# Cross attention of a Perceiver: VectorE's maxima ahead of the reciprocal of the pair before

### Which function is being tuned?

```python
q = query @ Wq + bq                       # query: layernorm of x, 16 x 64 x 256
k, v = split(context @ Wkv + bkv)         # context: 16 x 1024 x 256
scores = einsum('bhid,bhjd->bhij', q, k) * hd ** -0.5
scores = scores + bias_and_mask           # a mask in layer 0; a bias row and a padding mask in layer 1
attn = softmax(scores)                    # over 1024 keys
out = einsum('bhij,bhjd->bhid', attn, v) @ Wout + bout
```

### What was edited?

In every step VectorE takes the maxima of pair n first, and then the reciprocal of pair n-1. The copy of a weighed half (steps 2 and 6), which stood between the two, now stands ahead of both. Semaphores and their counts are as they were.

```diff
             def body(b, par):
                 for n in range(8):
-                    if n:
-                        invert(b, n - 1)
-                    elif not is_first(b):
-                        invert(b - 1, 7)
                     if n == 6:
                         copy_out(b, 0)
                     if n == 2 and not is_first(b):
                         copy_out(b - 1, 1)
                     maxima(b, par, n)
+                    if n:
+                        invert(b, n - 1)
+                    elif not is_first(b):
+                        invert(b - 1, 7)
                     two_before(copy_turn, b, n)
                     taken_at(b, par, n, rest_key, lambda b, par, piece: None)
             batches(dve, body)
```

### What did one profiled run look like?

One profiled execution on the slowest core, in us unless ns is written; L12 is line 12 of the kernel. 1 busy time (PEld: TensorE's weight loads), 2 busy tenths in 40 slices (PEclk: granted clock), 3 DMA queues, 4 the chain that ended last, 5 costly groups with the idle time before them and its releaser, 6 DMA issues. The chain is left out here.

```text
span 1446.6 us, 34710 instructions
## 1 busy us (share of the span) xinstructions
PE 1265.4 (87%) x12182; PEld 1057.4 (73%) x12182; DVE 970.5 (67%) x1993; ACT 761.0 (53%) x1374; POOL 641.6 (44%) x576
## 2 busy tenths in 40 slices
PE   4899999999998787389965999999999997866687
PEld 2788888888886565378853888888888886545454
DVE  5577777777776555454425677777777775765696
ACT  2577777777775111021222777777777774232221
POOL 4456656566553132052314456566566653235000
PEclk9999999999999875579986999999999998968799
DMA  5877787777763431534536777777767762001000
GB/s 186 197 203 178 184 206 175 194 183 183 200 148 75 63 30 34 185 94 171 180 116 200 193 197 179 194 178 184 204 176 196 191 153 51 28 1 63 0 15 15
DMA packets 108371, 202.63 MB, mean 140 GB/s; under 512 B 43645, under 2 KB 65182, under 8 KB 108032
## 3 DMA queue, kind: packets, MB, share of 16 engines
q1 hardware_dynamic: 106752, 197.64, 53.4%
q0 software_dynamic: 1536, 3.88, 0.9%
HBM read 90.42 MB, written 12.78 MB: 71 GB/s over the span
## 5 line engine op out<-in xcount | busy, mean ns | idle before, releaser
L647 POOL TENSOR_SCALAR cross_prob<-cross_prob,cross_inverse 128x1024 f32<-128x1024 f32 x256 | 287.8, 1124 | 361.0 <-DVE cross_inverse L480 361.0
L583 ACT ACTIVATE cross_prob<-cross_negated,cross_negmax 128x1024 f32<-128x1024 f32 x256 | 294.9, 1152 | 131.4 <-DVE cross_negmax L472 130.9
L472 DVE CUSTOM_DVE_ANT_0 cross_negated<-cross_scores,cross_bias 128x1024 f32<-128x1024 f32 x256 | 313.5, 1225 | 30.1 <-PE cross_scores L381 12.5
L394 PE MATMUL cross_turn<-ident,cross_prob 128*128 128x128 f32 x2048 | 270.8, 275 | 11.8 <-POOL cross_prob L647 10.9
L394 PEld LDWEIGHTS cross_turn<-ident,cross_prob 128*128 128x128 f32 x2048 | 240.9, 142 | 50.9 <-POOL cross_prob L647 14.5
L592 ACT COPY cross_probT<-cross_turn 128x512 f32<-128x512 f32 x256 | 149.3, 583 | 66.2 <-PE cross_turn L394 65.1
L488 DVE COPY cross_probT<-cross_turn 128x512 f32<-128x512 f32 x256 | 175.6, 686 | 5.3 <-PE cross_turn L394 5.3
L629 POOL TENSOR_TENSOR cross_ctx_lo<-cross_raw,cross_ctx_hi 128x512 fp32r<-128x512 f32 x128 | 166.9, 1308 | 15.9 <-ACT cross_ctx_hi L561 15.9
L381 PE MATMUL cross_scores<-cross_keys,cross_qbd 96*128 96x512 f32 x512 | 168.4, 410 | 2.4 <-DMA cross_keys<-cross_key_hi 2.4
L327 PE MATMUL cross_out<-cross_wv_hi,cross_ctx_lo 128*128 128x256 f32 x496 | 150.4, 303 | 0.0
L329 PE MATMUL cross_out<-cross_wv_hi,cross_ctx_hi 128*128 128x256 f32 x496 | 139.7, 282 | 0.0
(11 more groups left out here) (236 smaller groups left out, 2009.8 us busy)
## 6 DMA issues: line engine op xcount, KB each, us to landing
cross_keys<-cross_key_hi SPq DMA_DIRECT2D x512, 128.0 KB, 2.4
cross_raw<-in_ctxT SPq DMA_DIRECT2D x32, 1024.0 KB, 5.7
cross_keys<-cross_key_lo SPq DMA_DIRECT2D x256, 128.0 KB, 2.4
cross_bias<-bias_rows SPq DMA_DIRECT2D x32, 512.0 KB, 3.7
up_sb<-in_moe_w SPq DMA_DIRECT2D x8, 1024.0 KB, 9.6
down_sb<-in_moe_w SPq DMA_DIRECT2D x8, 1024.0 KB, 11.8
cross_stacked_q<-q_rows SPq DMA_DIRECT2D x96, 64.0 KB, 2.1
q_rows<-cross_negated SPq DMA_DIRECT2D x8, 256.0 KB, 2.3
```

What stands on the lines that cost most here:

```text
L394: last = pe.transpose(ps_t[part][:, k * P:(k + 1) * P], prob[n % 2][:, kt * P:(kt + 1) * P], ident)
L472: dve.tensor_tensor_reduce(negated[n % 2][:, :], ps_s[n % 2][:, :], bias_sb[par][:, :], -1.0, 3.0e38, ALU.add, ALU.min, negmax[:, n % 2:n ...
L583: act.activation(prob[n % 2][:, :], negated[n % 2][:, :], ACT.Exp, bias=negmax[:, n % 2:n % 2 + 1], scale=-1.0, accum_out=total[:, n % 2:n ...
L647: pool.tensor_scalar(prob[n % 2][:, :], prob[n % 2][:, :], inverse[:, n % 2:n % 2 + 1], 1.0, ALU.mult, ALU.mult).then_inc(prob_ready, 1)
```

### How long did it take before?

| what | value |
|---|---|
| median of 3 runs | 1445.81 us (1445.78 to 1448.63) |
| the profiled execution | 1448.41 us, span 1446.6 us |
| TensorE busy | 1265.4 us (87%) |
| VectorE busy | 970.5 us (67%) |
| ScalarE busy | 761.0 us (53%) |
| GpSimd busy | 641.6 us (44%) |

### What happened to the run time?

The kernel now needs 2.8% more time.

The changed kernel takes 1488.47 us (median of 4 runs, 1484.51 to 1490.74), the kernel before 1447.07 us in the same series: a ratio of 1.0283, 95% interval [1.0257, 1.0309]. The profiled execution took 1490.74 us, its span is 1488.9 us, 42.3 us more than the span before.

What follows compares the result with a forecast made beforehand. The prediction took TensorE to bound both cross loops. 54 us lost in full half batches, less some 10 us returned in the last batches, was written as net about 43 us slower: 1488 us, range 1455 to 1512.

Steps and rivals of the forecast that it cites:

- 54 us lost in the full half batches: Both cross loops: about 0.9 us lost per half batch, over some 60 full half batches, 54 us.
- some 10 us returned in the last batches: Last batch of each loop, where TensorE has no projections: the broken ring can return some 10 us.
- TensorE bounds the cross loops: Both cross loops: TensorE is busy for all of a 100 us stretch; VectorE has a quarter of it idle.
- a reciprocal behind them delays GpSimd's division: For one pair: the reciprocal ends at 255.40 instead of 254.14 us, the division at 256.70, against a load at 256.25.
- two late loads in a half batch: Transposes in full half batches: two late steps in four, 0.45 us late, or 0.47 us behind a weighing step.
- the step that was mis-sized: TensorE issues in order, so projections behind a late transpose wait too; lateness of 0.45 or 0.47 us counted as lost.
- the price that was too high: Full half batches: two late steps in four cost TensorE about 0.9 us per half batch.
- the ring: VectorE's maxima of pair n wait for the reciprocal of pair n-1 and so its exponentials on ScalarE; breaking it: some 10 us.
- The rival: Projections and weighing leave slack, the division ends in time; only last batches and small gaps count: about 1436 us; faster 0.10.

### Why was the prediction right, and which of its terms were off?

The forecast was 1488 us and the measured time is 1488.47 us. The direction and the mechanism were right; that the sum met the time within 1 us is luck. The forecast was 54 us lost in the full half batches less some 10 us returned in the last batches, which is 44 and not the 43 written. In the profiled executions the full halves cost 42.0 us, the last ones returned 2.2 us, and 2.5 us lie elsewhere: two terms that were off by 12 and 8 us, in opposite directions.

**The main cause.** The prediction said that TensorE bounds the cross loops and doesn't wait for VectorE's maxima, so that starting them earlier buys little, while a reciprocal behind them delays GpSimd's division and with it the transposes. That is what happened: the loads of the transposes stood idle for the division for 83.0 us instead of 14.5 us, and a full half batch (four pairs) grew from 13.11 to 13.86 us on average. With the division released by the exponentials instead (normalization left out), and VectorE's new order kept, the half batch was back at 13.11 us and the kernel took 1439.48 us, against 1448.64 us for the kernel before beside it. With only the copy of the weighed half moved ahead of the reciprocal, it took 1448.04 us. So it is the maxima ahead of the reciprocal, and only by way of the division.

**How late a load is.** The prediction expected two late loads in a half batch, by 0.45 and 0.47 us. Before, a load of the transposes began 0.24 us after its step's scores. In the changed kernel the load at 255.68 us, whose scores began at 254.99, was 0.45 us late; the next two of that half were late by 0.21 and 0.42 us. In the half behind it two were late, by 0.46 and 0.80 us.

**What a late load costs: the step that was mis-sized.** The prediction counted all of the 0.45 us as TensorE's time, twice in a half batch. But the load is due before the engine needs it: before the change, load and first matmul of the transposes began at 253.51 and 253.74 us, 0.23 us apart, while the scores were still running; in a late step both begin together (255.68). So 0.45 us cost 0.27 us (a step of 3.01 us instead of 2.74): 0.22 us beyond the head start, and 0.05 us by which the eight matmuls took longer (1.09 us instead of 1.04, their ends modelled). The other late loads fit the same sum: the one late by 0.21 us, less than the head start, cost only 0.04 us (2.82 us instead of 2.78), the one late by 0.80 us cost 0.62 us (3.40 instead of 2.78). The Trainium skill says in TensorE: Matmul & The Clock Gate, Step-by-step: what each phase is for, that the engine can pull weight loads ahead of running matmuls; the trace agrees by these 0.23 us.

**What was missed: GpSimd's list.** In every second half a division found GpSimd still at two other operations, of 1.03 and 1.29 us, which stand in its list behind the division before. The reciprocal was ready at 270.78 us and the division began at 271.56; its transposes' load was 0.80 us late, and that step grew by 0.62 us (2.78 to 3.40). With one of the two operations a step earlier the kernel took 1477.43 us, 11 us less than the changed kernel, 9.0 of them in the full halves. The Trainium skill calls GpSimd strictly first-in, first-out in each of its Q7 cores (TensorE: Matmul & The Clock Gate, Architectural detail: the array is 16× 32×32, not 1× 128×128). This case agrees: the ready division stood 0.78 us behind the other work. The missed list makes up for a part of the price that was too high: halves of 13.67 and 14.05 us are 0.56 and 0.94 us above 13.11, 0.75 on average, where 0.9 was forecast, and 56 full halves make 42 us instead of 54.

**What the last batches return.** The prediction gave some 10 us to the ring that the change breaks there: maxima that wait for the reciprocal of the pair before, and so for its exponentials. The last three halves of the loops returned 1.96 and 0.22 us. In the last half of each loop TensorE's granted clock was 0.73 before; after, it was 1.00 in the first loop and 0.73 in the second, so the 0.22 us is the return at the same clock. The ring was broken, but each division now waits for the next maxima, and the transposes of the last batch for the division. With the division released by the exponentials these halves took 31.9 us at a clock of 1.00, and with the old order and the same release 34.75 us where the clock was 1.00 as well. So without the new wait, and at the same clock, the broken ring is worth 2.9 us in a loop, 5.7 in both. Against the kernel before, these halves were 9.4 us shorter in both loops; that comes near the estimate of 10, but the rest of it goes with the clock, and no run shows whether VectorE's order has a part in that.

**The rival** in the prediction, that the projections and the weighing leave the division enough slack, falls with the 83.0 us of waits and the longer half batches.

### What carries over to other kernels?

Before an operation is put ahead of another on the same engine, look at what the one behind it releases, and follow it to the engine that is full: the slack is the distance from the end of that chain to the start that needs it (here 0.8 us before the change, from a division's end at 255.44 us to the load at 256.25, while the maxima take 1.2). How much of a delay beyond that is lost depends on how early the full engine asks for the result: here the loads ran 0.23 us ahead of their matmuls. Then check every list on the way, as an operation that becomes late runs into the work behind its predecessor there. The early start itself was worth nothing here in the full half batches, 13.11 us with either order once the division was free: TensorE already had work at hand.

### What was not expected of the hardware?

In the kernel before, TensorE's granted clock was 0.73 on average in the last half batch of both loops, where the engine has no projections and waits: in the first loop it stood at 1.00 (2.4 GHz) until about 463 us and then at 0.50 (1.2 GHz) until about 470. From 462 to 463 us, just before it fell, TensorE was busy for 8% of the time. In the changed kernel the clock stayed at 1.00 in the first loop's last half (484 to 495 us), though TensorE was idle from 486 to 487, and was 0.73 on average in the second (1252 to 1264 us). That half took 10.83 us at full clock and 12.48 us at the lower one, with the same program, so most of the 1.96 us that the first loop's end returned are the clock's and not the order's. What decides between the two is not shown.
